# A two-layer feature-cross network over nine sample tiles: where the half-width tiles stand, what is loaded behind the first rows, and how many accumulators layer 1 has

### What is the reference?

```python
# e: 39 features looked up per sample, each a vector of D = 16 floats (f32)
e = stack([tbl_f[ids[:, f]] for f in range(39)], axis=1)      # [B, 39, 16]
def cin(h, h0, W, b):
    z = einsum('bhd,bmd->bhmd', h, h0).reshape(B, -1, D)        # all products of pairs
    return relu(einsum('oc,bcd->bod', W, z) + b)
y0 = cin(e, e, W0, b0)                     # 128 outputs from 39 x 39 pairs
y1 = cin(y0[:, :64], e, W1, b1)            # 128 outputs from 64 x 39 pairs
s = concat([y0[:, 64:], y1], axis=1).sum(-1)                    # [B, 192]
h = relu(concat([s, dense], 1) @ W_top1 + b_top1)               # 512
h = relu(h @ W_top2 + b_top2)                                   # 256
out = h @ W_top3                                                # [B, 1]
```

### What was edited?

The widths become 16, 16 and seven times 32. One order serves all iterations but the last: six steps of layer 1, the four of layer 0, four of layer 1. W1 and the 13 replication matrices of layer 1 are loaded only when tile 0's rows are in, and the head's weights in iteration 5. Layer 0 of tiles 1 to 3 and nothing of layer 1 beyond tile 0 is replicated in PSUM. Layer 1 has two accumulators, taken in turn, and there are two PSUM slots where there were three. Tile 1 is prepared before the first iteration, tiles 2 and 3 one iteration ahead of their own, later ones two. The gathers of tiles 0 and 1 (ten) go at once; the eleventh to fourteenth wait for a step's products each, and the later ones for a step of VectorE each, with every third step skipped where the tile is a half one. Cut to its core:

```diff
-WIDTHS = [HALF] + [BT] * 7 + [HALF]
+WIDTHS = [HALF, HALF] + [BT] * 7
-START_ORDER = [(1, i) for i in range(S1 - 2)] + [(0, i) for i in range(S0)] + [(1, S1 - 2), (1, S1 - 1)]
-FIRST_ORDER = [(1, i) for i in range(4)] + [(0, i) for i in range(S0)] + [(1, i) for i in range(4, S1)]
-ORDER = [(0, 0), (0, 1), (1, 0), (1, 1), (0, 2), (0, 3)] + [(1, i) for i in range(2, S1)]
+ORDER = [(1, i) for i in range(6)] + [(0, i) for i in range(S0)] + [(1, i) for i in range(6, S1)]
-NZ, NREP, NEP, LAG = 8, 3, 3, 2
-PREPARE = {1: ((0, 5), (0, 6), (0, 7)), 2: ((0, 13), (1, 0), (1, 1)), 3: ((1, 11), (1, 12), (1, 13)),
-           4: ((2, 6), (2, 7), (2, 9)), 5: ((3, 3), (3, 4), (3, 5)), 6: ((3, 10), (3, 11), (3, 13))}
-PREPARE.update({k: ((k - 3, 11), (k - 3, 12), (k - 3, 10)) for k in range(7, NT)})
+NZ, NREP, NEP, LAG = 8, 2, 3, 2
+PREPARE = {1: ((0, -1), (0, -1), (0, -1)), 2: ((1, 1), (1, 2), (1, 4)), 3: ((2, 0), (2, 1), (2, 2)),
+           4: ((2, 10), (2, 11), (2, 12)), 5: ((3, 10), (3, 11), (3, 12))}
+PREPARE.update({k: ((k - 2, 8), (k - 2, 9), (k - 2, 10)) for k in range(6, NT)})
-MLP_TILES, MLP_T, MLP_AT = 6, 7, [4, 8, 12]
+MLP_TILES, MLP_T, MLP_AT = 6, 7, [2, 5, 9]
+MLP_LOADS = 5
+def paces():
+    steps = schedule()
+    return [n for n in range(S0, len(steps)) if WIDTHS[steps[n][0]] == BT or n % 3 < 2]
 def in_psum(t, layer, i):
-    return t == 0 or (t in (1, 2) and layer == 0) or (t in (2, 3) and layer == 1 and i >= LATE_STEP)
+    return t == 0 or (t in (1, 2, 3) and layer == 0)
...
-        accs = [ps[:, 2 * NREP, :], ps[:, 2 * NREP + 1, :]]
+        accs = [[ps[:, 2 * NREP, :]], [ps[:, 2 * NREP + 1, :], ps[:, 2 * NREP + 2, :]]]
+        def acc(layer, t):
+            return accs[layer][t % len(accs[layer])]
...
-            sp.dma_start(w1s[:, :, :], w1_all).then_inc(w1_in, 16)
+            sp.wait_ge(gathered[0], 16 * GATHERS[0])
+            sp.dma_start(sels[:, C0:C1, :], sel_slots[:, C0:C1, :]).then_inc(sels_in, 16)
+            sp.dma_start(w1s[:, 0:S1, :], w1_all[:, 0:S1, :]).then_inc(w1_in, 16)
+            sp.dma_start(w1s[:, S1:C1, :], w1_all[:, S1:C1, :]).then_inc(w1_in, 16)
...
-                        pool.wait_ge(z_made, k + 1)
+                        pool.wait_ge(z_made, pace[k - S0] + 1)
...
-                if first_step and t:
-                    pe.wait_ge(y1_out if layer else y0_out, t if layer else 3 * t)
+                if first_step and t and fresh:
+                    pe.wait_ge(y1_out if layer else y0_out, t - 1 if layer else 3 * t)
```

More of the change, by code:

```diff
@@ L52 @@
 KEEP_UP = [2, 2, 2]
-LATE_STEP = 8
-MLP_TILES, MLP_T, MLP_AT = 6, 7, [4, 8, 12]
+MLP_TILES, MLP_T, MLP_AT = 6, 7, [2, 5, 9]
+MLP_LOADS = 5
 MLP_ROWS = [(0, STARTS[MLP_TILES]), (STARTS[MLP_TILES], B)]
@@ L92, in steps_of @@
 def steps_of(t):
-    return LAST_ORDER if t == NT - 1 else ORDER if t > 4 else FIRST_ORDER if t else START_ORDER
+    return LAST_ORDER if t == NT - 1 else ORDER
 def schedule():
@@ L122, in psum_users @@
     for t in range(NT):
+        users += [("base", k) for k in prepared_in(t, -1, 2)]
         for p, (layer, i) in enumerate(steps_of(t)):
@@ L198, in dlrm_cin_program @@
         ps = ctx.enter_context(nc.psum_tensor("ps", [128, 8, 512], f32))
-        accs = [ps[:, 2 * NREP, :], ps[:, 2 * NREP + 1, :]]
+        accs = [[ps[:, 2 * NREP, :]], [ps[:, 2 * NREP + 1, :], ps[:, 2 * NREP + 2, :]]]
+        spare = 2 * NREP + 3
+        def acc(layer, t):
+            return accs[layer][t % len(accs[layer])]
         def mlp_bank(run, layer, m):
             if run:
-                return ps[:, (m, 4)[layer], :]
+                return ps[:, (m, spare)[layer], :]
             return slot((f"mlp {layer}", run))[:, m // 2 if layer == 0 else 0, :]
         def last_out():
-            return ps[0:last, 4, 0:N2]
+            return ps[0:last, spare, 0:N2]
         def mlp_out_of(run, layer, m):
@@ L223, in dlrm_cin_program @@
         w1_in = sem("w1_in")
+        sels_in = sem("sels_in")
         mlp_in = sem("mlp_in")
@@ L316, in rotations @@
                     sp.dma_start(rot(t, lo, hi), src).then_inc(rots_in(t, j)[0], 16)
[L318 to L325, removed]
             for t in range(1, NT):
@@ L330, in _ @@
                 rotations(t)
+                if t == MLP_LOADS:
+                    for tile, src in ((dense[:, :], dense_t), (top1a[:, :], wt1[H1:H1 + L1, :]),
+                                      (top1b[H1:128, :], wt1[0:H1, :]), (top1b[0:DENSE, :], wt1[H1 + L1:, :]),
+                                      (biast1[:, :], bt1), (top2[:, :, :], wt2.rearrange("(k p) n -> p k n", p=128)),
+                                      (biast2[:, :], bt2), (top3[:, :], wt3), (bias_row[:, :], bt2_row),
+                                      (identity[:, :], unit),
+                                      (top3_row[:, :], wt3_row[0:1, :].to_broadcast([last, N2]))):
+                        sp.dma_start(tile, src).then_inc(mlp_in, 16)
             for run, (lo, hi) in enumerate(MLP_ROWS):
@@ L338, in _ @@
         def _(pool):
+            pace = paces()
             pool.wait_ge(idx_made, 1)
@@ L380, in products @@
                 t, layer, i = order[n]
+                fresh = layer == 0 or t >= len(accs[1])
                 first_step, final = i == 0, i == (S1 if layer else S0) - 1
-                if first_step and t:
-                    pe.wait_ge(y1_out if layer else y0_out, t if layer else 3 * t)
+                if first_step and t and fresh:
+                    pe.wait_ge(y1_out if layer else y0_out, t - 1 if layer else 3 * t)
                 pe.wait_ge(z_made, n + 1)
@@ L388, in products @@
                     weights = w1s[0:r, s, :] if layer else w0s[0:r, s, :]
-                    last = nc.tensor.matmul(accs[layer][:, 0:cols(t)], weights, z[0:r, n % NZ, c, 0:cols(t)],
+                    last = nc.tensor.matmul(acc(layer, t)[:, 0:cols(t)], weights, z[0:r, n % NZ, c, 0:cols(t)],
                                             start=first_step and c == 0,
@@ L438, in keep_up @@
                 for _ in range(n):
-                    nc.tensor.matmul(accs[0], sels[:, 0, :], ep[:, 0, :], start=True, stop=True)
+                    nc.tensor.matmul(acc(0, 0), sels[:, 0, :], ep[:, 0, :], start=True, stop=True)
             def last_run():
@@ L458, in last_run @@
                 pe.wait_ge(last_made, 1)
-                nc.tensor.matmul(ps[0:1, 5, 0:n], last_score[:, :], identity[:, :], start=True, stop=True)\
+                nc.tensor.matmul(acc(1, NT)[0:1, 0:n], last_score[:, :], identity[:, :], start=True, stop=True)\
                     .then_inc(s_done, 1)
@@ L469, in _ @@
                 products(n)
-            pe.wait_ge(w1_in, 16)
+            pe.wait_ge(sels_in, 16)
             n = S0
             for t in range(NT):
+                for k in prepared_in(t, -1, 2):
+                    replicate_base(k)
                 for p, (layer, i) in enumerate(steps_of(t)):
@@ L476, in _ @@
                     if n - LAG >= S0:
+                        if n - LAG == S0:
+                            pe.wait_ge(w1_in, 32)
                         products(n - LAG)
@@ L539, in layer0_out @@
                 for half in (slice(0, H1), slice(H1, 128)):
-                    nc.scalar.activation(y2[half, t % 2, 0:w], accs[0][0:H1, 0:w], ACT.Relu, bias=bias0[0:H1, :])\
+                    nc.scalar.activation(y2[half, t % 2, 0:w], acc(0, t)[0:H1, 0:w], ACT.Relu, bias=bias0[0:H1, :])\
                         .then_inc(y0_out, 1)
-                nc.scalar.activation(relus[H1:128, t % 2, 1, 0:w], accs[0][H1:128, 0:w], ACT.Relu,
+                nc.scalar.activation(relus[H1:128, t % 2, 1, 0:w], acc(0, t)[H1:128, 0:w], ACT.Relu,
                                      bias=bias0[H1:128, :]).then_inc(y0_out, 1)
@@ L548, in layer1_out @@
                     act.wait_ge(feat_made, t - 1)
-                nc.scalar.activation(relus[:, t % 2, 0, 0:cols(t)], accs[1][:, 0:cols(t)], ACT.Relu, bias=bias1[:, :])\
+                nc.scalar.activation(relus[:, t % 2, 0, 0:cols(t)], acc(1, t)[:, 0:cols(t)], ACT.Relu, bias=bias1[:, :])\
                     .then_inc(y1_out, 1)
@@ L584, in last_hidden @@
                 act.wait_ge(s_done, 2)
-                nc.scalar.activation(score[:, lo:hi], ps[0:1, 5, 0:n], ACT.Copy).then_inc(s_made, 1)
+                nc.scalar.activation(score[:, lo:hi], acc(1, NT)[0:1, 0:n], ACT.Copy).then_inc(s_made, 1)
             act.dma_start(first[:, :], first_row).then_inc(ids_loaded, 16)
-            for tile, src in ((selb[:, :], sel_bent), (fold[:, :], fold_rows), (sels[:, :, :], sel_slots)):
+            for tile, src in ((selb[:, :], sel_bent), (fold[:, :], fold_rows), (sels[:, 0:C0, :], sel_slots[:, 0:C0, :])):
                 act.dma_start(tile, src).then_inc(consts_in, 16)
@@ L592, in _ @@
             base_out(0)
+            prepare(1)
             act.wait_ge(biases_in, 16 * BIASES)
             layer0_out(0)
-            prepare(1)
             base_out(1)
@@ L607, in _ @@
```

(13 more changed lines are left out.)

### Where does the old version spend its time?

The page is one execution under the profiler, slowest core; times in us unless marked ns, Lnnn a source line. Parts: engine busy times, 40 slices in busy tenths (PEclk is TensorE's granted clock), DMA queues, the critical chain, the costliest instruction groups (busy, mean ns, idle before and its releaser), DMA issues.

```text
span 260.4 us, 1887 instructions; the slowest of 8 cores (247.1 to 260.4 us)
## 1 busy us (share of the span) xinstructions
PE 222.9 (86%) x622; PEld 109.3 (42%) x622; DVE 160.5 (62%) x176; ACT 45.3 (17%) x87; POOL 91.8 (35%) x84
## 2 busy tenths in 40 slices
PE   0009867969999929998999899999999999999897
PEld 0007633434443404443444344344434446654584
DVE  3133725374798029686947999689959658824520
ACT  1011301060040201402241204113010301410111
POOL 3774774435588408657763840000000000000000
PEclk9999985898999986999999999999999999999999
DMA  6827102999596289329979999959953600000000
GB/s 148 262 65 155 21 6 68 276 265 297 157 262 199 66 235 312 94 43 276 370 205 351 363 237 259 353 155 289 332 172 121 201 2 3 0 0 0 0 3 0
DMA packets 26488, 43.12 MB, mean 166 GB/s; under 512 B 3876, under 2 KB 8393, under 8 KB 26350
## 3 DMA queue, kind: packets, MB, share of 16 engines
q1 hardware_dynamic: 21574, 38.61, 47.6%
q0 software_dynamic: 2560, 0.66, 4.2%
q10 hardware_dynamic: 2344, 3.73, 4.1%
HBM read 39.99 MB, written 3.00 MB: 165 GB/s over the span
## 4 chain that ended last, share of the span: by engine, by line
PE 78%; issue 8%; DVE 3%; DMA 3%; another core or an unknown queue 3%; ACT 3%; POOL 2%; ACTq 0%; DVEq 0%
PE ps L389 69%; PE ps L376 3%; DMA rows<-tables,idx 3%; POOL rows L348 2%; PE ps L427 1%; PE ps L411 1%; ACT relus L549 1%; ACT rots L523 1%; DVE z L660 1%; PE ps L367 1%; PE ps L454 1%; DVE ep L682 1%; PE ps L369 1%; PE ps L420 0%
## 5 line engine op out<-in xcount | busy, mean ns | idle before, releaser
L389 PE MATMUL ps<-z,w1s 128*128 128x512 f32 (+2 forms) x360 | 149.4, 560 | 4.6 <-ACT relus L549 3.4
L348 POOL DMA_INDIRECT rows<-tables,idx x80 | 91.6, 1144 | 60.9 <-DVE z L660 38.3
L389 PEld LDWEIGHTS ps<-z,w1s 128*128 128x128 f32 (+1 forms) x360 | 68.2, 194 | 74.4 <-issue 62.0
L660 DVE TENSOR_TENSOR z<-rots,y 128x1024 f32<-128x1024 f32 (+1 forms) x76 | 84.8, 1147 | 22.7 <-PE ps L389 21.8
L389 PE MATMUL ps<-z,w0s 117*128 117x512 f32 (+1 forms) x126 | 55.7, 588 | 5.2 <-DVE z L660 5.2
L389 PEld LDWEIGHTS ps<-z,w0s 117*128 117x128 f32 x126 | 25.6, 208 | 31.7 <-issue 28.7
L660 DVE TENSOR_TENSOR z<-rots 117x1024 f32<-117x1024 f32 (+2 forms) x24 | 23.6, 1008 | 19.1 <-issue 12.6
L367 PE MATMUL ps<-ep,selb 128*128 128x512 bf16 (+1 forms) x9 | 3.3, 366 | 23.9 <-DVE ep L692 19.3
L660 DVE TENSOR_TENSOR z<-ps,y 128x512 f32<-128x512 f32 (+1 forms) x14 | 11.5, 838 | 17.8 <-PE ps L376 9.9
L540 ACT ACTIVATE y<-ps,bias 64x512 f32<-64x512 f32 (+1 forms) x18 | 11.4, 633 | 48.7 <-PE ps L389 48.5
L660 DVE TENSOR_TENSOR z<-ps,rots 117x1024 f32<-117x1024 f32 (+2 forms) x12 | 10.9, 932 | 9.9 <-PE ps L376 5.3
(11 more groups left out here) (45 smaller groups left out, 43.9 us busy)
## 6 DMA issues: line engine op xcount, KB each, us to landing
rots<-copies SPq DMA_DIRECT2D x40, 768.0 KB, 11.0
rots<-copies SPq DMA_DIRECT2D x6, 384.0 KB, 3.5
copies<-rots ACTq DMA_DIRECT2D x7, 234.0 KB
w1s<-w_all SPq DMA_DIRECT2D x1, 1280.0 KB
rows<-tables,idx POOLq DMA_INDIRECT x80
rots<-copies SPq DMA_DIRECT2D x5, 256.0 KB
copies<-rots ACTq DMA_DIRECT2D x7, 156.0 KB
sels<-sel_slots ACTq DMA_DIRECT2D x1, 640.0 KB
```

The source lines that it names most:

```text
L348: pool.indirect_dma_start(rows[:, t, j * D:(j + 1) * D], None, tables, bass.IndirectOffsetOnAxis(ap=idx[:, at:at + 1], axis=0))\
L389: last = nc.tensor.matmul(accs[layer][:, 0:cols(t)], weights, z[0:r, n % NZ, c, 0:cols(t)], start=first_step and c == 0, stop=final and c ...
L660: nc.vector.tensor_tensor(z[0:r, n % NZ, 0:w, 0:c], operand, factor.unsqueeze(1).to_broadcast([r, w, c]), ALU.mult).then_inc(z_made, 1)
```

### What were the times without the change?

| | |
|---|---|
| time, median of 3 runs | 264.52 us (263.63 to 265.36) |
| the profiled execution | 262.19 us; span of its slowest core (core 4) 260.4 us |
| spans of cores 0 to 3 | 250.8, 250.7, 247.1, 250.6 us |
| spans of cores 4 to 7 | 260.4, 256.5, 255.1, 260.0 us |
| mean granted TensorE clock, core 2 / core 4 | 0.993 / 0.961 |
| TensorE matmul busy | 222.9 us (86%), of which 205.1 us the products |
| VectorE / ScalarE / GpSimd busy | 160.5 / 45.3 / 91.8 us |
| DMA | 43.12 MB, mean 166 GB/s |
| chain that ended last | TensorE 78%, nothing shown ("issue") 8%, DVE 3%, DMA 3%, unknown queue 3%, ACT 3% |

### What did the forecast say?

TensorE, busy 86% of the span, was taken to bound the kernel. The terms: 264.5 - 4 + 1.5 - 14 - 2 - 1 + 1.5 + 2 = 248.5 us, range 241 to 257.

### What happened to the run time?

The kernel now needs 8.2% less time.

| | before | after |
|---|---|---|
| time, median of 4 runs | 264.24 us | 243.37 us |
| ratio, 95% interval | | 0.918 (0.911 to 0.925) |
| the profiled execution; span of its slowest core | 262.19; 260.4 us | 241.76; 239.9 us |
| median span of cores 0 to 3 / of cores 4 to 7 | 250.6 / 258.3 us | 238.5 / 237.9 us |
| granted clock, median of cores 0 to 3 / of cores 4 to 7 | 0.980 / 0.970 | 0.996 / 1.000 |

What follows compares the result with a forecast made beforehand.

Steps and rivals of the forecast that it cites:

- The start: Before TensorE's first product: with 1.7 MB of loads moved behind tile 0's rows, these come at about 12 us; -4 us.
- the size of the give-back: Ahead of tile 0's layer 1: tile 1's gathers share the queues with the moved loads, a 1.5 us wait comes back.
- The middle of the slowest core: 30 to 60 and 80 to 100 us: of 19 us idle or lost to the clock, 12 to 16 come back.
- the wait for tile 3's rotations: 80 to 100 us, tile 3's layer 0: 6.0 us idle and 1.7 us clock; its first product waited 12.64 us.
- waits on an unknown queue: Part of the first stretch, 30 to 60 us (6.6 us idle, 4.9 us clock): some of it may stay.
- every layer 0 some 10 us behind its rotations: After the change: every layer 0 comes at place six, some 10 us after its rotations are due.
- The accumulators: Waits on the layer-1 accumulator, 0.78 us, four times 3.4 us in all, mostly go: -2 us.
- The end: Last tile whole: closing eviction and sum 0.3 and 0.5 us longer, last head 96 rows for 80; +1.5 us.
- More transfers on the slower half: New transfers of about 2 MB and preparing two iterations ahead for three: perhaps 2 us on the slower die.
- The half tile: One replicated tile is half as wide: -1 us.

### Why the forecast held, and which of its terms were off

The time, 243.4 us, lay in the forecast range of 241 to 257 us, 5.1 us below the likeliest value of 248.5. The direction and the reading of where the slowest core lost its time held; which part of the change would give it back, and how much, did not in several of the terms. That the sum still held is partly luck: the largest single part of the gain comes from a change, the pacing of the gathers, that it gave no price.

**Main cause.** On cores 4 to 7 TensorE's completion signals (the semaphores that it raises when a matmul is done) no longer come late, and on all cores waits of TensorE are gone. Cores 0 to 3, which never had late signals, went from 250.6 to 238.5 us, 12.1 us; cores 4 to 7 went from 258.3 to 237.9 us, 20.4 us. The 8.3 us between the two go with the late signals and the lowered clock behind them, and one edit brings about as much back: with each later gather of GpSimd waiting for the very next step as before, and nothing else put back, the kernel took 251.9 us for 243.4, 8.5 us more, all of it on cores 4 to 7 (246.0 us for 237.9, against 238.6 for 238.5 on the others). Replicating tile 3's layer 0 in PSUM, done alone on the kernel before, took 6.5 us off (257.45 us for 264.0). With a single accumulator for layer 1 the new kernel took 249.5 us, 6.1 us more; but the kernel before lost only 3.4 us to such waits, so that at most 3.4 us of this is gain over it. With the loads early again it took 244.5 us, 1.1 us more. Counted so they come to 19.5 of the 20.9 us; they were taken from two starting points and can overlap, and the other parts (order, where the second half tile stands, two slots for three, preparing later) were not run by themselves.

The profiles of the two slowest cores agree. Their spans differ by 20.5 us: TensorE idles 4.4 us less in the first 20 us, 1.0 us more from 20 to 30, 6.2 us less from 30 to 60, 2.6 us less from 80 to 100 and 0.8 us less behind that, and its busy time is 7.5 us shorter for the same products, 6.6 us of which was clock lost between 30 and 60 and between 80 and 100 us.

**The start.** The forecast took 4 us off it, and it was 4.6 on the slowest cores (TensorE's first matmul at 14.66 us for 19.27) and 3.5 as the median of all (14.7 for 18.2). Behind it the forecast let 1.5 us come back, as tile 1's rows would share the queues with the loads moved behind tile 0's. More came back. With the loads early again, TensorE began 3.7 us later (median of the cores), tile 1's base came 1.7 us later, and the end was 1.1 us later: 2.6 of 3.7 us. The step that failed was the size of the give-back: with the 1.7 MB deferred, tile 1's rows were used 5.8 us after their last gather was issued (21.38 for 15.60), where tile 0's rows had been used 7.6 us after theirs before the change (16.46 for 8.88). Where the rest went behind tile 1's base was not followed.

**The middle of the slowest core.** The forecast expected 12 to 16 us back from two stretches, and 15.4 came: 11.1 from the first and 4.3 from the second, idle time and clock together. The second, the wait for tile 3's rotations between 80 and 100 us, was priced at 6.0 us of idle time and 1.7 us of clock, and removed by the seven replications in PSUM. That mechanism held: alone it gave 6.5 us, and TensorE's busy time in that stretch rose from 14.04 us at clock 0.88 to 19.17 us at 1.00. The first, between 30 and 60 us, was put down to tile 1 being whole and prepared late, and the forecast said that its waits on an unknown queue might stay. This was the wrong step in the explanation. Those waits were the stretch, and they were no queue's: they were waits for TensorE's signals. On the slowest core VectorE idled 4.3 us, until 40.60 us, and ScalarE began at 40.70 us what TensorE was recorded to have finished at 37.03 us, both 0.02 us behind the signal that they waited for, while GpSimd had issued gathers back to back until 38.4 us. In the new kernel, with tile 1 small and prepared at once, bringing back only the dense issue brought the late signals back: TensorE busy 21.6 us of 30 at clock 0.84 on one core, where it is 29.5 us at 1.00. The forecast did not price the pacing at all. The timeline of core 4 of the kernel before:

```profile
36.65 0.38 PE L369 MATMUL ps<-ep,sels 128*128 128x512 bf16 x1
...
40.60 0.69 DVE L660 TENSOR_TENSOR z<-ps,y 128x512 f32<-128x512 f32 x1 [4.32 <-remote]
40.70 1.02 ACT L523 ACTIVATE rots<-ps 128x1024 f32<-128x1024 f32 x1 [8.09 <-remote]
```

"Remote" marks a wait whose end the profile ties to no instruction; in the code the step waits for TensorE's replication and the copy for its base matmul.

**Why back-to-back gathers go with late signals stays open.** Shown is that unpacing them brings the delay, on cores 4 to 7 and not on cores 0 to 3 (246.0 us median span for 237.9, against 238.6 for 238.5), at the same 1.25 us from gather to gather on both. What is late is the signal of a finished TensorE instruction, by up to 6.6 us behind its recorded end. The Trainium skill, in "SBUF — State Buffer", section "SBUF: two separate sides", describes a port pair that VectorE and GpSimd share, which one locks for a whole instruction, and says that TensorE and ScalarE never wait on anyone. By that rule VectorE could be held up by a GpSimd instruction, and TensorE and ScalarE could not; in the trace it is TensorE's signals that are late, and VectorE and ScalarE start 0.02 us behind them, so this lock alone is not the explanation. Whether TensorE's work or only its signals were held up is not shown, as the ends of matmuls are modelled; five signals within 0.20 us, for matmuls recorded over some 2.5 us, speak for the signals. Whether fewer gathers in flight on a core, or on all eight at once, is what helps was not tried.

**The accumulators.** The forecast took 2 us for the waits on the layer-1 eviction, from the four that the kernel before had (3.4 us in all). That was the wrong count. The old order put steps of layer 0 between the two tiles' layer 1 in the late iterations, and so hid some of these waits; the new order has layer 1 next to layer 1 at every change of tile. With one accumulator it would have waited eight times, 8.7 us in all on the slowest core, and ended 6.1 us later. The new order is only cheap because of the second accumulator.

**The end.** The whole last tile was to cost 1.5 us. From the start of the last eviction to the score it took 6.1 us (232.07 to 238.14) for 6.0 before (252.67 to 258.67). The eviction is 0.69 us for 0.47 and the sum 1.02 for 0.58, but TensorE was then busy with the head's first part and filler matmuls, until 254.6 us before, so the longer chain hid behind it.

**More transfers on the slower half.** The forecast added 2 us for 2 MB more and for preparing later. 45.25 MB went for 43.12, and what it cost is less than the difference it was to show in: the halves are level, 238.5 and 237.9 us. The 3.3 us that TensorE still waits near 97 us is of this kind, the rotations of the first tile that has none of its steps in PSUM, and less than the 5.2 us that the kernel before waited there. The forecast had every layer 0 some 10 us behind its rotations; for this tile the copy to DRAM alone took 8.4 us on full DMA engines, and the margin was gone.

**The half tile.** The forecast took 1 us for a replicated tile that is half as wide. No run has this alone; TensorE's busy time in these replications fell from 13.2 to 11.8 us, a part of which can be the clock.

### What carries over to other kernels?

Price a second buffer by the waits that the new order would have without it, not by those of the old order. Do not count a start that comes earlier as gained before you have looked at the next thing that the deferred loads delay: here 2.0 of 3.7 us were gone ten microseconds later. When several engines start late on some cores with no releaser shown, look up in the code which semaphore each of them waits for, and who raises it: here all waited for TensorE, and no engine that began late was itself the cause. Then look at what GpSimd is issuing, and try spacing its gathers by waits on later steps; one such line was the largest single part here.

### What did the runs show that was not expected?

- With gathers issued every 1.25 us, TensorE's completion signals come up to 6.6 us late on cores 4 to 7, and VectorE, ScalarE and GpSimd wait for them; cores 0 to 3 are left alone: 246.0 and 238.6 us median span. Skipping every third step in the half tiles was enough to level them.
- The lowered clock followed these delays: 0.84 over 30 us on one core, where TensorE had idled 5.6 us in one piece, and 1.00 with the paced gathers. Of the 20.9 us, up to 7.5 us is less busy time for the same products.
- An early start is easily lost again: with 1.7 MB of loads issued at 12 us, the rows whose last gather was issued at 15.6 us were used only at 21.4 us.
